# New orders around gathered row tiles 8, 10, 12 and 14 in a graph layer on one core

**Trace summary.** One profiled execution on the slowest core, in us unless ns is written; L12 is line 12 of the kernel. 1 busy time (PEld: TensorE's weight loads), 2 busy tenths in 40 slices (PEclk: granted clock), 3 DMA queues, 4 the chain that ended last, 5 costly groups with the idle time before them and its releaser, 6 DMA issues.

```text
span 178.8 us, 2002 instructions
## 1 busy us (share of the span) xinstructions
PE 128.4 (72%) x578; PEld 75.9 (42%) x582; DVE 118.0 (66%) x271; ACT 95.3 (53%) x145; POOL 60.6 (34%) x97
## 2 busy tenths in 40 slices
PE   0689992999899894990199079897399997006960
PEld 0664451455455443570036025564137574004950
DVE  0899980969996859998194064295386366977232
ACT  3787954468989440000580180792799949911000
POOL 2545332312630000001883004772787832321000
PEclk9999999699999999999669957999759999755795
DMA  5999999269969982006339507339649331111101
GB/s 183 400 398 402 406 401 271 69 178 235 307 150 230 321 342 63 0 8 133 134 102 271 201 0 264 103 103 306 269 120 291 127 111 59 59 59 59 62 4 62
DMA packets 18480, 32.45 MB, mean 182 GB/s; under 512 B 8033, under 2 KB 10850, under 8 KB 16930
## 3 DMA queue, kind: packets, MB, share of 16 engines
q1 hardware_dynamic: 17074, 28.48, 48.9%
q0 software_dynamic: 960, 2.36, 4.5%
q10 hardware_dynamic: 432, 1.44, 2.4%
HBM read 24.66 MB, written 6.30 MB: 173 GB/s over the span
## 4 chain that ended last, share of the span: by engine, by line
DVE 23%; DMA 19%; issue 18%; ACT 11%; POOL 11%; PE 9%; SPq 1%; POOLq 0%; DVEq 0%; ACTq 0%
DMA raw<-adj_t 14%; PE acc L1330 5%; ACT junk L564 5%; POOL narrow L834 4%; DVE st L1003 4%; DMA h_iT<-h_i 3%; DVE ring L1114 3%; POOL raw L819 3%; POOL rs L741 3%; DVE most L1061 3%; PE acc L1343 2%; DVE x_sb L1262 2%; ACT ring L613 2%; ACT h_i L583 2%; DVE lo L1055 2%
## 5 line engine op out<-in xcount | busy, mean ns | idle before, releaser
L1400 PE MATMUL acc<-sup_h,hi 128*128 128x512 f16 (+1 forms) x144 | 38.5, 435 | 19.0 <-ACT hi L556 18.3
L741 POOL TENSOR_TENSOR rs<-ve,minus_half 128x1 f32<-128x1 f32 (+2 forms) x21 | 16.9, 803 | 67.4 <-DVE ve L1014 67.2
L556 ACT ACTIVATE hi<-raw 128x2048 f16<-128x2048 f32 x7 | 13.3, 1905 | 43.1 <-DMA raw<-adj_t 43.1
L1406 PE MATMUL acc<-sup,lo 128*128 128x512 f32 (+1 forms) x144 | 33.1, 384 | 1.0 <-DVE lo L1055 1.0
L1400 PEld LDWEIGHTS acc<-sup_h,hi 128*128 128x128 f16 x144 | 16.2, 118 | 39.9 <-ACT hi L556 19.6
L1107 DVE TENSOR_TENSOR lo<-raw,hi 128x2048 fp32r<-128x2048 f32 x7 | 16.0, 2289 | 21.8 <-ACT hi L556 16.1
L1406 PEld LDWEIGHTS acc<-sup,lo 128*128 128x128 f32 x144 | 25.8, 197 | 6.2 <-DVE lo L1055 1.2
L564 ACT ACTIVATE junk<-raw,below 128x2048 uint8<-128x2048 f32 x12 | 23.8, 1987 | 0.0
L1348 PE MATMUL acc<-sup,lo 128*128 128x512 f32 x64 | 21.8, 452 | 0.0
L1003 DVE BATCH_NORM_STATS2 st<-x_sb 128x6 f32<-128x512 f32 x29 | 19.4, 685 | 0.4
L1330 PE MATMUL acc<-w_q,h_qT 128*128 128x512 bf16 x60 | 16.5, 397 | 4.3 <-DVE h_qT L1044 3.9
(11 more groups left out here) (117 smaller groups left out, 140.2 us busy)
## 6 DMA issues: line engine op xcount, KB each, us to landing
raw<-adj_t SPq DMA_DIRECT2D x11, 1024.0 KB, 7.4
raw<-adj_t SPq DMA_DIRECT2D x8, 512.0 KB, 11.0
out<-ring SPq DMA_DIRECT2D x15, 256.0 KB, 2.1
x_sb<-x SPq DMA_DIRECT2D x3, 1024.0 KB, 14.2
sup_d<-sup_h SPq DMA_DIRECT2D x16, 128.0 KB
w_sb<-weight SPq DMA_DIRECT2D x4, 258.0 KB, 3.9
raw<-adj_t ACTq DMA_DIRECT2D x1, 1024.0 KB
x_sb<-x SPq DMA_DIRECT2D x1, 512.0 KB, 5.7
```

The lines of the kernel that those rows point to most:

```text
L741: nc.gpsimd.tensor_tensor(rs[:, a:a + m], ve[:, a:a + m], minus_half[:, 0:m], ALU.pow).then_inc(r_ready, 1)
L1400: nc.tensor.matmul(bank[:, cols], part(hi, k % PARTS, j), sup_h[:, j, cols], start=(j == 0), stop=False)
L1406: ins = nc.tensor.matmul(bank[:, cols], part(lo, k % PARTS, j), sup[:, j, cols], start=False, stop=(j == T - 1))
```

**Starting point.**

| | before |
|---|---|
| time, median of 3 (lowest, highest) | 182.28 us (181.17, 183.86) |
| the profiled execution: time, span | 180.63, 178.8 us |
| busy: PE, DVE, ACT, POOL | 128.4, 118.0, 95.3, 60.6 us |
| L564 ACT, screening of a tile, x12 | 23.8 us, 1987 ns each |
| L556 ACT, `hi` of a whole tile, x7 | 13.3 us, 1905 ns each; 43.1 us idle before, for the load of raw |
| L1107 DVE, `lo` of a whole tile, x7 | 16.0 us, 2289 ns each |

**Task.**

```python
h = jnp.maximum(_layernorm(x, axis=-1), 0.0)
# first layer: 4-bit h times 3-bit weights, ReLU, 4 bits again: the support; then adj times the support
x = x + _L0_gnn_ref(h, adj, ...)
h = jnp.maximum(_layernorm(x, axis=-1), 0.0)
# second layer: attention over pairs, masked by a 1500 x 1500 matrix
x = x + _L1_gnn_ref(h, adj, ...)
return x
...
    support = jnp.matmul(x / act_delta, weight_q / wgt_delta)
    support = support * act_delta * wgt_delta
    support = jax.nn.relu(support)
    support_q = _act_quant(support, act_alpha2, bit)
    output = jnp.matmul(adj / adj_scaling_factor, support_q / support_delta)
    return output * adj_scaling_factor * support_delta
```

**Patch.** The gathered tiles are 8, 10, 12 and 14 instead of 9, 11, 13 and 14, and the bookkeeping for several batches of lists goes. Loads of late tiles move ahead of the list's round trip, stores of the support go by fours, the second half of the half loads is issued by ScalarE. The first gather is ahead of the roots on GpSimd; the ReLUs of tiles 0 to 3 take the scale from GpSimd, which also subtracts x there. The flag's matmul and its read go behind the last tile. The second parts of the first stage stay as they were (`POOL_LO = [0]`).

```diff
-SPARSE = (9, 11, 13, 14)
+SPARSE = (8, 10, 12, 14)
...
+    POOL_LO = [0]
+    VECTOR_LO = [p for p in range(4 * (GT + 1)) if p not in POOL_LO]
...
+        def load_half(eng, n):
+
+            if n >= 4:
+                eng.wait_ge(flagged, n - 3)
+            cols = slice(n % 2 * HALF, (n % 2 + 1) * HALF)
+            eng.dma_start(half_place(n), adj_t[SPARSE[n // 2], :, cols]).then_inc(half_in[half_slot(n)], 16)
...
-                store_sup(j - TURN)
-                if j >= T - 2:
-                    load_half(4 + j - T + 2)
+            load_adj(GT + 1)
             sp.dma_start(sup_d[0:1, :], sup_h[0:1, 0, :]).then_inc(sup_stored, 16)
-            load_half(6)
-            store_sup(T - TURN)
-            load_adj(GT + 1)
-            store_sup(T - TURN + 1)
-            load_half(7)
-            for j in range(T - TURN + 2, T):
-                store_sup(j)
-            for n in range(min(S, NB + LATE)):
+            for g in range(3):
+                store_sup(g)
+            load_adj(GT + 2)
+            store_sup(3)
+            for n in range(S):
                 load_own(n)
-            turn_lists(0)
-            nxt = GT + 2
+            load_adj(GT + 3)
+            load_adj(GT + 4)
+            turn_lists()
+            nxt = GT + 5
             for s in range(GT, T):
-                upto = min(ND, RAW + 2 + (s - GT))
-                while nxt < upto:
+                if nxt < ND:
                     load_adj(nxt)
                     nxt += 1
...
             def relu2(t):
-                act.wait_ge(centred, second_no(t))
-                if t >= RING:
+                if t < GT:
+
+                    act.wait_ge(scaled, 2)
+                    nc.scalar.activation(ring[:, t % RING, :], x_sb[:, t, :], ACT.Relu, bias=nb[:, t:t + 1],
+                                         scale=nm[:, t:t + 1]).then_inc(yp_ready, 1)
+                else:
+                    act.wait_ge(var_ready, FIRST - EARLY + second_no(t))
                     act.wait_ge(out_stored[t % RING], 16 * (t // RING))
...
+                if j in (12, 13):
+                    for n in (2 * j - 20, 2 * j - 19):
+                        load_half(act, n)
                 if j == T + 1:
                     split_hi(GT + 1)
+            for _ in range(2):
+                screen_ones(seen)
+                seen += 1
             for s in range(GT, T):
...
-            gathered = 0
+            gather_rows(0)
+            gather_sup(0)
+            gathered = 1
             for s in range(GT, T):
                 a, m = second_ln[s - GT]
                 pool.wait_ge(var_ready, FIRST - EARLY + 1 + s - GT)
                 inverse_root(a, m)
-                while gathered < S and SPARSE[gathered] <= s + LOOK + 1:
+                if s == GT:
+                    pool.wait_ge(r_ready, FIRST + 1)
+                    nc.gpsimd.tensor_scalar(nm[:, 0:GT], rs[:, 0:GT], -1.0, None, ALU.mult).then_inc(scaled, 1)
+                    nc.gpsimd.tensor_tensor(nb[:, 0:GT], mv[:, 0:GT, 0], rs[:, 0:GT], ALU.mult).then_inc(scaled, 1)
+                    for t in range(GT):
+                        pool.wait_ge(yp_ready, t + 1)
+                        nc.gpsimd.tensor_tensor(ring[:, t % RING, :], ring[:, t % RING, :], x_sb[:, t, :],
+                                                ALU.subtract).then_inc(first_out, 1)
+                if gathered < S and SPARSE[gathered] - s <= 4:
...
-                if j in (11, 12) or 13 < j < T + 2:
-                    flag_half(j - 9 if j < 13 else j - 10)
+                if j == 11:
+                    flag_half(2)
+                    flag_half(3)
+                if 13 <= j < T + 1:
+                    flag_half(j - 9)
...
+            list_values()
+            lo_of_piece(T + 2)
+            lo_of_piece(T + 3)
+            split_lo(GT + 1)
+            take_members()
+            for r in range(PICKED // 8):
+                find(r)
+            find_places()
...
+                if s == GT:
+                    split_lo(ordinal(s + 2))
...
-                if s + 1 == T:
-                    dve.wait_ge(flag_sum, 1)
-                    nc.vector.tensor_copy(flag[:, :], acc[0][:, 0:1]).then_inc(flag_ready, 1)
+            dve.wait_ge(flag_sum, 1)
+            nc.vector.tensor_copy(flag[:, :], acc[0][:, 0:1]).then_inc(flag_ready, 1)
...
             for t in range(GT, T):
-                if t == T - 1:
-                    pe.wait_ge(row_counted, 1)
-                    pe.wait_ge(x1_ready, 9)
-                    nc.tensor.matmul(acc[0][:, 0:1], ones[:, :], ones_row[:, 1:2], start=True, stop=True).then_inc(flag_sum, 1)
                 if t in SPARSE:
                     aggregate_picked(t)
                 else:
                     aggregate(t)
+            pe.wait_ge(row_counted, 1)
+            pe.wait_ge(x1_ready, 9)
+            nc.tensor.matmul(acc[0][:, 0:1], ones[:, :], ones_row[:, 1:2], start=True, stop=True).then_inc(flag_sum, 1)
```

More of the change, by code:

```diff
@@ L25 @@
 S_SCALE, S_WA, S_AA, S_AA2 = range(4)
-C_RSC, C_RWA, C_RAA, C_RAA2, C_QIN, C_SUP0, C_SUP, C_OUT0, C_OUT, C_W, C_IQ, C_IQ2 = range(12)
+C_RSC, C_RWA, C_RAA, C_RAA2, C_QIN, C_SUP0, C_SUP, C_OUT0, C_OUT, C_W, C_IQ, C_IQ2, C_NEG = range(13)
 W_MEAN, W_D, W_SQ, W_ND, W_VAR, W_ROOT, W_SCALE, W_BIAS = range(8)
 LOW_SUM = -32768.0
-SPARSE = (9, 11, 13, 14)
+SPARSE = (8, 10, 12, 14)
 LISTS = 8
@@ L122, in gnn_kernel @@
         low = sb("low", [P, 4 * (GT + 1) + ND - GT - 1], F32)
-        most = sb("most", [P, NB, T], F32)
+        most = sb("most", [P, S, T], F32)
         node = sb("node", [P, S, T], BF16)
[L125 to L128, removed]
+        value = sb("value", [P, 2, S * LISTS], BF16)
+        base = sb("base", [P, 1 + 2 * S], F32)
+        beyond = sb("beyond", [P, 2], F32)
+        at_sb = sb("at_sb", [P, 2, S * BLOCKS], I32)
         ones_row = sb("ones_row", [P, 4], F32)
@@ L148, in gnn_kernel @@
         early_junk = ring[:, 2, :]
-        picked_late = over("picked_late", [P, LATE, (BLOCKS + 1) * P], F32, w_at + 4 * (D + 8))
-        rest_early = over("rest_early", [P, NB, (BLOCKS + 1) * P], F32R, raw_at + (RAW + 1) * CHUNK * 4)
-        rest_late = over("rest_late", [P, LATE, (BLOCKS + 1) * P], F32R, w_at + 4 * (D + 8))
+        narrow = over("narrow", [P, S, BLOCKS * D], F16, w_q_at)
+        rest = over("rest", [P, S, (BLOCKS + 1) * P], F32R, raw_at + (RAW + 1) * CHUNK * 4)
         high = over("high", [P, 2, (BLOCKS + 1) * P], F16, w_i_at + CHUNK)
-        narrow = over("narrow", [P, NARROW, BLOCKS * D], F16, w_q_at)
         members = over("members", [P, SPAN], F32, w_at)
@@ L204, in gnn_kernel @@
         beyond_ready = sem("beyond_ready")
-        at_out = [sem(f"at_out{b}") for b in range(BATCHES)]
-        at_in = [sem(f"at_in{b}") for b in range(BATCHES)]
+        at_out = sem("at_out")
+        at_in = sem("at_in")
         sup_stored = sem("sup_stored")
@@ L213, in gnn_kernel @@
         wide_ready = sem("wide_ready")
-        centred = sem("centred")
+        scaled = sem("scaled")
+        first_out = sem("first_out")
         half_ready = sem("half_ready")
@@ L333, in wait_lo, with base_at @@
             if k <= GT:
-                wait_lo_piece(eng, 4 * k + 3)
-                if k == 0:
-                    eng.wait_ge(lo_by_pool, 1)
+                for p in range(4 * k, 4 * k + 4):
+                    wait_lo_piece(eng, p)
             else:
                 eng.wait_ge(lo_ready, k - GT)
+        def base_at(i):
+            return base[:, 1 + S + i:2 + S + i]
         def ordinal(t):
@@ L360, in half_place @@
             return raw[:, RAW + b // 2, b % 2 * HALF:(b % 2 + 1) * HALF]
-        def half_round(n):
-            return len([m for m in range(n + 1) if half_slot(m) == half_slot(n)])
         def picked(n):
[L367 to L379, removed]
+            return raw[:, RAW, n * (BLOCKS + 1) * P:(n + 1) * (BLOCKS + 1) * P]
+        def load_half(eng, n):
[3 more added lines that the diff above has]
+            eng.dma_start(half_place(n), adj_t[SPARSE[n // 2], :, cols]).then_inc(half_in[half_slot(n)], 16)
         def wait_used(eng, n):
@@ L437, in load_own, with store_sup @@
                 sp.dma_start(picked(n)[:, BLOCKS * P:], adj_t[t, :, t * P:(t + 1) * P]).then_inc(own_in[n], 16)
[L439 to L448, removed]
+            def store_sup(g):
+                sp.wait_ge(sup_h_ready, 4 * g + 4)
+                sp.dma_start(sup_d[1 + 4 * g * P:1 + (4 * g + 4) * P, :].rearrange("(i p) d -> p i d", p=P),
+                             sup_h[:, 4 * g:4 * g + 4, :]).then_inc(sup_stored, 16)
@@ L449, in turn_lists @@
+            def turn_lists():
+                sp.wait_ge(found_ready, 2)
+                sp.dma_start(at_d.rearrange("y (q s) -> q y s", s=PICKED), found_at[0:S * LISTS, :, :]).then_inc(at_out, 16)
+                sp.wait_ge(at_out, 16)
                 for y in range(2):
-                    sp.dma_start(at_sb[:, b, y, :].rearrange("p (n j) -> p n j", j=BLOCKS),
```

(81 more changed lines are left out.)

114 lines of the change are left out of this document (40 added, 74 removed).

**Predicted.** The late stage was taken as bound by TensorE: tile 7 near 99, then 7.3, four pairs 36.4, last split 1 and lag 5 end TensorE near 149; with the tail, span about 156, plus 1.8 gives 158 us, range 150 to 168.

**Outcome.** New time over old: 0.909, so faster.

| | before | after |
|---|---|---|
| time, median of 4 runs beside each other (lowest, highest) | 182.42 us (181.17, 183.86) | 165.94 us (165.22, 166.28) |
| ratio to before, 95% interval | | 0.909 [0.902, 0.916] |
| span of the profiled execution | 178.8 us | 164.2 us |
| end of TensorE's last dense tile | 172.7 us | 152.7 us |
| from there to the end | 6.1 us | 11.5 us |

The kernel is 16.5 us faster, 8 us slower than the 158 us forecast, and inside the range of 150 to 168. Four of the medians further down (175.32, 177.08, 171.99 and 186.41 us) hold one slow run, over 1.5% above that kernel's fastest; without it they are 0.1 to 0.7 us lower, and no reading changes.

What follows compares the result with a forecast made beforehand.

Steps and rivals of the forecast that it cites:

- The loads: Before tile 6: issuing the loads of tiles 6, 7 and 9 ahead of the list's round trip removes TensorE's 8.14 us wait.
- The new wait before tile 7: Split of tile 7 stands behind ReLUs waiting for GpSimd's first gather; TensorE stands about 10 us, tile 7 starts near 99.
- The pace of a pair: Late stage: a gathered and a dense tile together take 9.1 us of TensorE at full clock; four pairs 36.4.
- the lag: Late stage: 5 us added in all, as ScalarE needs about 9.6 us for a pair while it still screens.
- The tail: After TensorE's end near 149: 6 us, growing by 1 because the flag's read now follows the last result.
- the wait before the flag: Before tile 15: TensorE's 10.12 us wait for VectorE's counts goes away with the flag matmul moved behind that tile.
- The choice of tiles: Late stage: alternating dense and gathered tiles gives each split one whole pair of time; no separate size given.
- The other way round: Strongest opposing case: early half loads starve first-stage transposes, ReLUs behind the gather hold splits at every step; slower 0.02.
- that case: Both removed waits (18.3 us) given back through starved transposes and held splits, with the longer tail: 187 us.
- The sum: Whole kernel: tile 7 near 99, TensorE's end near 149, then the tail; span about 156, time 1.8 above it.

**Why the prediction held in its main part, and where it missed.**

**The main cause.** The kernel went from 182.4 to 165.9 us mainly because two waits of TensorE in the late stage, 8.14 us for a load and 10.12 us for the flag, were ordered away. With the loads of the late tiles put back behind the list's round trip the changed kernel took 175.3 us, with the flag's matmul put back ahead of tile 15 it took 171.9, with both 177.1. With both and the old gathered tiles it took 186.4, and with the old gathered tiles alone 166.9. So on the old tiles the two moves are worth 19.5 us, enough for the whole gain of 16.5 us. On the new tiles they are worth 11.1 us, and the choice of tiles 9.3 (186.4 to 177.1) where it is made before them, so the gain has no shares that hold in every order. What is left of the change brought no gain: with all three put back the kernel was 3.7 us slower than the kernel before (186.4 against 182.7), and which part costs that was not tried.

**The loads: right.** The prediction said that the 8.14 us before tile 6 go away, since its load would no longer stand behind the list. Tile 6 started at 79.32 us with no wait. Putting the loads back alone costs 9.4 us, as much as it delays tile 7 (104.96 against 95.49 us).

**The new wait before tile 7: right in size, but not on the path.** It said that ScalarE's split of tile 7 would stand behind ReLUs that wait for GpSimd's first gather, 10 us, and put tile 7 near 99. The wait was 8.89 us and tile 7 started at 95.49; the gather had been put at 9.3 us and took 7.5 (81.47 to 88.99). But its place in the sum was wrong: with the split moved ahead of the ReLUs, tile 7 started at 87.30 us and the time was 165.0 us, no measurable difference. What sets the steps behind it is GpSimd's queue: the root of tile 5, behind which the next gather stands, was at 101.82 us there and at 101.75 without the edit.

**The pace of a pair: the term that was mis-sized.** The prediction gave a pair 9.1 us of TensorE and added 5 us of lag in all, as ScalarE's 9.6 us of work. Pairs took 13.6, 12.7 and 10.9 us. From tile 7's start to TensorE's end it had 49.7 us (7.3 + 36.4 + 1 + 5), and it was 57.2 (95.49 to 152.7), 7.5 us more. The step that failed is the lag: it looked for the pace in ScalarE's work and not in a queue that other engines go round through. The two pairs that started at 106.42 and 120.03 us took together 8.1 us more than twice 9.1, which is 3.1 beyond the lag. What set them is a ring: an inverse root, six gather calls of one tile behind it on GpSimd, the next root behind them, then VectorE's result, sum and statistics, which the following root waits for, 12.77 us. With three of the six calls issued one step earlier, pairs took 11.0, 9.7 and 9.9 us and the kernel 159.8. That edit also lets the gathered rows land earlier, but the landing was not the limit: statistics behind it were ready at 133.38 us, and their root stood behind the calls until 137.67.

Another 3.6 us are in the steps of tiles 7 and 13, which the prediction took at full clock. Their first 16 matmuls took 5.63 and 5.31 us against 3.63 and began behind waits of 8.89 and 1.93 us; the granted clock was 0.50 of 2.4 GHz from 95.5 to 99.0 us, which is 1.2, and 0.66 from 132.75 to 137.7, a stretch in part at 1.2. The last 0.8 us are tile 15's, which waited 1.29 us for its `lo`.

**The tail: wrong.** It took the tail as 6 us plus 1 for the flag's read. It was 11.5. The step that failed is that the wait before the flag was counted as gained in full. TensorE had stood there for VectorE's leftover work, which goes on whether TensorE waits or not. Behind the `lo` of tile 15 (ready at 146.76 us) VectorE still had the results of tiles 12, 13 and 14, two sums and the counts, and came to tile 15's own sum only at 155.61, though TensorE's last matmul of that tile ended at 152.7 (150.52 + 2.15). From the end of that `lo` VectorE had 17.4 us to go and TensorE 5.9, which leaves 11.5. With three of the six calls a step earlier it was 17.3 and 5.9, so the tail stayed though the pairs were shorter. So the flag's move is worth 5.9 us and not 10. Where the flag was put back, the tail was 6.1 us again.

**The choice of tiles: no gain here.** The prediction said that alternating gives each split a whole pair of time. With the tiles 9, 11, 13 and 14 and all else changed the time was 166.9 against 165.9 us, within the uncertainty. It matters only where loads are late and the flag early (186.4 against 177.1).

**The other way round.** The prediction feared that the early half loads starve the first stage, and that the ReLUs behind the gather hold the splits at every step. The first did not show: tile 4 started at 64.65 us against 63.44. The second came true in part, and through the widenings: the splits of tiles 11 and 13 stood behind ones that had waited 3.35 and 3.63 us for gathered rows, and TensorE waited 2.74 and 1.93 us for these splits. Its 187 us for that case do not follow from its terms, as 158 + 18.3 is 176.3 with the longer tail in the 158 already.

**The sum.** Forecast span 156, measured 164.2: tile 7 was 3.5 us earlier, TensorE's work from there 7.5 longer and the tail 4.5 longer (11.5 against 7), which makes 8.5; the forecast's own rounding is the rest. So the direction is earned, but that 166 lies inside the range is in part luck: terms 12 us too small met one 3.5 us too large.

**What to carry to other kernels.**

A wait of the bound engine for another engine's backlog is not gained by moving the wait: price it by the work that the other engine still has to do at the end, and check the tail. Where an engine's queue mixes long calls with short steps that others wait for, follow the queue round once (root, calls, root, result, statistics, root) and compare that turn with the bound engine's time for the same work; spreading the calls over the steps is worth the difference, but only if no call comes later than its use allows. Undo the parts of a change together as well as alone: here 9.4 and 5.9 us made 11.1 on one order of tiles and 19.5 on the other.

**What the runs showed of the hardware.**

Several of GpSimd's instructions stretched where they met a subtraction of VectorE (two tensors of SBUF in). In the kernel after, the root at 144.64 us took 2.53 us beside the subtraction of a whole tile at 144.48 (2.28 us). Roots beside the shorter subtraction of a gathered tile (0.68 us, as at 115.34 and 140.82) took 0.93 us, and roots with VectorE idle 0.55 to 0.59. The gather call at 121.67, beside the subtraction from 120.58 to 122.86, took 2.01 us against the usual 0.95; the call at 120.42, which had begun before that subtraction, took 0.95. Two neighbouring roots in the timeline of GpSimd after, the first beside a whole tile's subtraction and the second with VectorE idle:

```profile
144.64 2.53 POOL L734 TENSOR_TENSOR rs<-ve,minus_half 128x1 f32<-128x1 f32 x1 [2.73 <-DVE ve L1017]
149.90 0.55 POOL L734 TENSOR_TENSOR rs<-ve,minus_half 128x1 f32<-128x1 f32 x1 [2.73 <-DVE ve L1017]
```

The Trainium skill, page "GPSIMD Engine Reference", section "1. Specifications", says that GpSimd shares its SBUF interfaces with VectorE and contends with VectorE instructions that have two SBUF inputs. The stretched roots and the call at 121.67 agree with that; the call at 120.42 overlapped the same subtraction and was not stretched.

A gather call's end in the profile is not its landing: the last call of the gather that GpSimd began at 116.62 us ended at 124.94 (123.99 + 0.95), and ScalarE's widening of its rows, which waited for them, began at 126.72, 1.8 us later:

```profile
126.72 1.49 ACT L589 ACTIVATE wide<-narrow 128x1536 fp32r<-128x1536 f16 x1 [3.63 <-DMA narrow<-sup_d,at_sb]
```

The Trainium skill, page "Perfetto Trace Analysis", section "DMA Instruction — SWDGE (GPSIMD)", says that the profiler ends such an instruction when its descriptors are written and not when the data has moved. The trace agrees.
